# Two 8-wide-head attentions: the tensor engine's code written out, first scores of a half before the last values of the one before, projections at other steps, queries stored in two pieces

**Profile.** The page is one execution under the profiler, slowest core; times in us unless marked ns, Lnnn a source line. Parts: engine busy times, 40 slices in busy tenths (PEclk is TensorE's granted clock), DMA queues, the critical chain, the costliest instruction groups (busy, mean ns, idle before and its releaser), DMA issues.

```text
span 4075.6 us, 77556 instructions
## 1 busy us (share of the span) xinstructions
PE 3714.0 (91%) x26700; PEld 1368.1 (34%) x26704; DVE 1717.2 (42%) x1661; ACT 2599.4 (64%) x2756; POOL 465.7 (11%) x1844
## 2 busy tenths in 40 slices
PE   7999989899989999999999999978888888798989
PEld 4333222333543333333333333331111111355444
DVE  4212211222347777777777777740000000443344
ACT  5888888887335555555555555459999999302321
POOL 1222212121000000000000000002222222100210
PEclk8999999999989999999999999989999999898989
DMA  5223222211211111111111110050101000100000
GB/s 180 83 71 91 71 76 77 77 67 62 72 39 37 41 37 41 37 41 36 42 36 41 38 38 10 1 158 3 36 3 36 3 3 0 40 26 1 0 10 28
DMA packets 109781, 182.10 MB, mean 45 GB/s; under 512 B 23668, under 2 KB 46864, under 8 KB 107376
## 3 DMA queue, kind: packets, MB, share of 16 engines
q1 hardware_dynamic: 109552, 178.74, 14.1%
HBM read 107.13 MB, written 71.57 MB: 44 GB/s over the span
## 4 chain that ended last, share of the span: by engine, by line
PE 69%; ACT 15%; issue 10%; DVE 4%; ACTq 1%; SPq 0%; DMA 0%; DVEq 0%; POOLq 0%; POOL 0%
PE ps L629 17%; PE ps L654 17%; ACT probs L971 14%; PE ps L459 6%; PE ps L447 5%; PE ps L533 3%; PE ps L427 3%; PE ps L424 3%; PE ps L512 2%; PE ps L787 2%; PE ps L798 2%; PE ps L846 2%; PE ps L860 1%; PE ps L519 1%; PE ps L252 1%
## 5 line engine op out<-in xcount | busy, mean ns | idle before, releaser
L971 ACT ACTIVATE probs<-ps 128x1024 f32<-128x1024 f32 x1632 | 1522.7, 1084 | 187.2 <-PE ps L447 187.0
L1068 ACT ACTIVATE probs<-ps 128x1024 f32<-128x1024 f32 x816 | 836.1, 1025 | 593.9 <-PE ps L629 579.4
L1699 DVE TENSOR_TENSOR vbuf<-vbuf,probs 128x1024 f32<-128x1024 f32 (+1 forms) x800 | 972.3, 1223 | 333.4 <-ACT probs L1068 333.4
L459 PE MATMUL ps<-probs,vst 128*32 128x512 f32 x6528 | 888.6, 617 | 140.1 <-ACT probs L971 139.7
L447 PE MATMUL ps<-qz,kst 32*128 32x512 f32 x3264 | 420.5, 503 | 71.9 <-ACT probs L971 53.4
L447 PEld LDWEIGHTS ps<-qz,kst 32*128 32x128 f32 x3264 | 163.6, 184 | 770.2 <-ACT probs L971 346.8
L1527 DVE COPY qs<-ps 128x512 f32<-128x512 f32 (+1 forms) x208 | 141.7, 681 | 661.5 <-PE ps L427 339.4
L1221 POOL CAST kst<-kb 128x128 fp32r x816 | 241.7, 296 | 1428.6 <-PE ps L459 1312.9
L629 PE MATMUL ps<-probs,kb 64*64 64x512 f32 x2560 | 332.3, 589 | 0.0
L1565 DVE COPY work<-ps 128x512 f32 x16 | 11.1, 692 | 699.1 <-PE ps L459 699.1
L629 PE MATMUL ps<-probs,qz 64*64 64x512 f32 x2048 | 267.8, 594 | 6.3 <-issue 6.0
(11 more groups left out here) (364 smaller groups left out, 3051.8 us busy)
## 6 DMA issues: line engine op xcount, KB each, us to landing
kv_scratch<-qs SPq DMA_DIRECT2D x192, 256.0 KB, 2.0
kb<-k_scratch SPq DMA_DIRECT2D x24, 816.0 KB, 7.1
kb<-kv_scratch SPq DMA_DIRECT2D x72, 256.0 KB, 2.9
qz<-kv_scratch SPq DMA_DIRECT2D x64, 256.0 KB, 2.9
k_scratch<-klo SPq DMA_DIRECT2D x24, 512.0 KB, 3.1
vbuf<-in_L_ffn_W SPq DMA_DIRECT2D x32, 256.0 KB, 3.1
klo<-kv_scratch SPq DMA_DIRECT2D x32, 256.0 KB, 2.9
qs<-kv_scratch SPq DMA_DIRECT2D x24, 256.0 KB, 2.9
```

What stands on the lines that cost most here:

```text
L459: mm = pe.matmul(ps[32 * j:32 * j + 32, 6 + half, :], vst[:, r, 32 * j:32 * j + 32], probs[:, r, j * HT:(j + 1) * HT], start=start, stop=stop)
L971: act.activation(probs[:, r, b * T:(b + 1) * T].rearrange("p (h n) -> p h n", h=2), ps[:, 2 * buf:2 * buf + 2, :], ACT.Exp, scale=HD8 ** - ...
L1068: act.activation(pr1[:, (u + 2 * odd) % 4], ps[:, 2 * b:2 * b + 2, :], ACT.Exp, scale=HD64 ** -0.5)\
L1699: dve.tensor_tensor(sum1[0:k, odd, h], sum1[0:k, odd, h], e, ALU.add).then_inc(s["added"], 1)
```

**Old kernel.**

| what | us |
|---|---|
| median of three runs | 4072.26 |
| the profiled execution, its own time | 4077.3 |
| its span in the profile | 4075.6 |
| TensorE busy | 3714.0 (91%) |
| ScalarE busy | 2599.4 (64%) |
| VectorE busy | 1717.2 (42%) |
| GpSimd busy | 465.7 (11%) |

**Computes.**

```python
x = x + _L0_xattn_ref(_layernorm(x), ctx_768, ...)   # 16 heads x 8
x = x + _L0_ffn_ref(_layernorm(x), ...)              # 8 experts
x = x + _L1_xattn_ref(_layernorm(x), ctx_768, ...)   # 16 heads x 64
x = x + _L1_ffn_ref(_layernorm(x), ...)
x = x + _L2_xattn_ref(_layernorm(x), ctx_768, ctx_768, ...)   # 16 heads x 8
...
# one 8-wide attention:
q = (query @ Wq + bq).reshape(B, Nq, H, D).transpose(0, 2, 1, 3)     # D = 8
k = (key_value @ Wk + bk).reshape(B, Nkv, H, D).transpose(0, 2, 1, 3)
v = (key_value @ Wv + bv).reshape(B, Nkv, H, D).transpose(0, 2, 1, 3)
attn = softmax(einsum('bhqd,bhkd->bhqk', q, k) * D ** -0.5)
x = einsum('bhqk,bhkd->bqhd', attn, v).reshape(B, Nq, Cq) @ Wo + bo
```

**Change tried.** In the normal mode (`mode` 0) TensorE's code for both attentions is written out without loops by `straight`; the loops remain for the other mode. In it the first scores of the next half are issued before the last `av` of a half. Layer 0's projections stand at the steps of `JOB_STEPS` (0, 3, 4, 6, 8, 10, 12, 13, ..., 46) where they stood at 0, 1, 3, 5, 7, 9, 11, 12, ..., 46. Keys come back from DRAM in parts of 5, 3 and 5 chunks where they were 5, 4 and 4, and at other times. The queries are stored to DRAM as 32 rows (the first group) and later the other 96, where all went at once.

```diff
+JOB_STEPS = [0] + [3 + k * (ST - RING - 3) // (JOBS - 1) for k in range(JOBS - 1)]
-KPARTS = ((0, 5), (5, 9), (9, NC))
-KWHEN = {6: ((0, 0), (0, 1)), 7: ((0, 2), (0, 3)), 10: ((1, 0), (1, 1)), 11: ((1, 2), (1, 3))}
-KFIRST = KPARTS[-1][0] * (HT // P)
+KPARTS = ((0, 5), (5, 8), (8, NC))
+KWHEN = {0: {6: ((0, 0), (0, 1)), 7: ((0, 2), (0, 3)), 9: ((1, 0), (1, 1)), 10: ((1, 2), (1, 3))},
+         1: {6: ((0, 0), (0, 1)), 7: ((0, 2), (0, 3)), 9: ((1, 0), (1, 1), (1, 2), (1, 3))}}
+QSTORE = {0: 6, 1: 9}
+QLOAD = {0: 8, 1: 11}
+KFIRST = KPARTS[-1][0] * (HT // P) // RING * RING
...
+                def straight():
+
+                    queries_ready(0, 0)
+                    qk(0, TILES[layer], 0)
+                    for gh in range(2 * NG):
+                        g, half = gh // 2, gh % 2
+                        for t in range(ST):
+                            at = gh * ST + t + TILES[layer]
+                            if t + 1 < ST:
+                                qk(half, at + 1, (t + 1) % RING)
+                            elif gh + 1 < 2 * NG:
+                                queries_ready((gh + 1) // 2, 1 - half)
+                                qk(1 - half, at + 1, 0)
+                            if n == 0:
+                                projections1(g, half, [divmod(k, NC) for k in range(JOBS) if JOB_STEPS[k] == t - RING])
+                            av(g, half, at, t % RING, t == 0, t + 1 == ST)
+                            if t == RING - 1 and gh:
+                                denominators(gh - 1, 1 - half)
...
-                if n == 0:
-                    group(first_group, 0)
-                    with pe.Fori(1, NG) as g:
-                        group(g, 0)
-                else:
-                    with pe.Fori(0, NG // 2) as gi:
-                        for par in range(2):
-                            group(gi, par)
+                with pe.If(mode >= 1):
...
+                with pe.Else():
+                    straight()
...
+                dve.wait_ge(s["q_scr"], 32 * (n + 1))
...
-                    if c == (10 if n else 6):
-                        sp.wait_ge(s["q_split"], QSPLIT[layer] + 3)
-                        sp.dma_start(qscr[n], qs[:, :, :].rearrange("p l n -> p (l n)").unsqueeze(1).to_broadcast([P, 2, 2 * T]))\
-                            .then_inc(s["q_scr"], 16)
...
+                    if c == QSTORE[n]:
+                        sp.wait_ge(s["q_split"], QSPLIT[layer] + 3)
+                        queries_out8(n, 0, 32)
+                    if c == QLOAD[n]:
+                        sp.wait_ge(s["q_scr"], 32 * n + 16)
                         queries_in8(n, 0, 0)
+                queries_out8(n, 32, P)
                 stored(n, NC)
...
+            def queries_out8(n, r0, r1):
+
+                parts = qs[r0:r1, :, :].rearrange("p l n -> p (l n)").unsqueeze(1).to_broadcast([r1 - r0, 2, 2 * T])
+                sp.dma_start(qscr[n, r0:r1], parts).then_inc(s["q_scr"], 16)
```

More of the change, by code:

```diff
@@ L409, in attention8, with projections1 @@
                 first_group = 0
-                def projections1(g, half, step):
+                def projections1(g, half, jobs):
                     w = [w64[:, 2 * half + m, :] for m in range(2)]
                     bank = ps[:, 7 - half, :]
-                    m = step // JSTEPS
-                    for c in JOBS_AT[step % JSTEPS]:
+                    for m, c in jobs:
                         c0, wd = CHUNKS[c]
@@ L428, in projections1, with queries_ready, qk, av @@
                         mm.then_inc(s["kv_proj"], 1)
+                def queries_ready(g, half):
+                    pe.wait_ge(s[f"q_in{half}"], g * (16 * G) + 16 * G * (NG * n + 1))
+                def qk(half, t, r):
+                    pe.wait_ge(s["staged"], (t - TILES[layer]) * 2 + STAGED[layer] + 2)
+                    pe.wait_ge(s["exp_done"], (t - TILES[layer]) * 2 + UNITS[layer] + 2)
+                    for j in range(G):
+                        band = slice(32 * j, 32 * j + 32)
+                        mm = pe.matmul(ps[:, (4 * r + j) % (2 * RING), :], kst[band, r, :], qh[band, half, :],
+                                       start=True, stop=True)
+                        if j % 2:
+                            mm.then_inc(s["scores_ready"], 1)
+                def av(g, half, t, r, start, stop):
+                    if start:
+                        pe.wait_ge(s["o_done"], g * 2 + half + SUMS[layer] + 1)
+                        if n == 0:
+                            pe.wait_ge(s["kv_moved"], (g * 2 + half) * JOBS + 1)
+                    pe.wait_ge(s["exp_done"], (t - TILES[layer]) * 2 + UNITS[layer] + 2 + RING)
+                    for j in range(G):
+                        mm = pe.matmul(ps[32 * j:32 * j + 32, 6 + half, :], vst[:, r, 32 * j:32 * j + 32],
+                                       probs[:, r, j * HT:(j + 1) * HT], start=start, stop=stop)
+                    mm.then_inc(s["av_done"], 1)
                 def group(gi, par):
@@ L433, in qk_maxima @@
                         def qk_maxima():
+                            queries_ready(g, half)
                             for j in range(G):
@@ L437, in qk_maxima @@
                             return mm
[L439 to L454, removed]
-                                if n == 0:
[L456 to L464, removed]
+                        maxima(layer, g * 2 + half, G, 2 * ST, qk_maxima)
                         def last_sums():
@@ L475, in last_sums @@
                                     denominators(3, 1)
+                        first = (g * 2 + half) * ST + TILES[layer]
                         if n == 0:
-                            stream_jobs(local + TILES[layer], qk, av, last_sums, lambda step: projections1(g, half, step))
-                        else:
-                            stream(local + TILES[layer], qk, av, last_sums)
+                            stream_jobs(first, lambda t, r: qk(half, t, r), lambda *at: av(g, half, *at), last_sums,
+                                        lambda step: projections1(g, half, [(step // JSTEPS, c) for c in JOBS_AT[step % JSTEPS]]))
+                        else:
+                            stream(first, lambda t, r: qk(half, t, r), lambda *at: av(g, half, *at), last_sums)
+                def straight():
[10 more added lines that the diff above has]
+                                qk(1 - half, at + 1, 0)
+                            if n == 0:
+                                projections1(g, half, [divmod(k, NC) for k in range(JOBS) if JOB_STEPS[k] == t - RING])
+                            av(g, half, at, t % RING, t == 0, t + 1 == ST)
+                            if t == RING - 1 and gh:
+                                denominators(gh - 1, 1 - half)
                 pe.wait_ge(s["v_copied"], CHUNKED[layer] + NVG)
@@ L484, in attention8 @@
                 pe.wait_ge(s["q_split"], QSPLIT[layer] + 3)
-                if n == 0:
-                    group(first_group, 0)
-                    with pe.Fori(1, NG) as g:
-                        group(g, 0)
-                else:
-                    with pe.Fori(0, NG // 2) as gi:
-                        for par in range(2):
-                            group(gi, par)
+                with pe.If(mode >= 1):
+                    if n == 0:
+                        group(first_group, 0)
+                        with pe.Fori(1, NG) as g:
+                            group(g, 0)
+                    else:
+                        with pe.Fori(0, NG // 2) as gi:
+                            for par in range(2):
+                                group(gi, par)
+                with pe.Else():
+                    straight()
                 denominators(2 * NG - 1, 1)
@@ L2006, in attention8 @@
                         .then_inc(s[f"k_scr{c % 2}"], 16)
-                    if c == (10 if n else 6):
-                        sp.wait_ge(s["q_split"], QSPLIT[layer] + 3)
-                        sp.dma_start(qscr[n], qs[:, :, :].rearrange("p l n -> p (l n)").unsqueeze(1).to_broadcast([P, 2, 2 * T]))\
-                            .then_inc(s["q_scr"], 16)
-                    for part, j in KWHEN[c] if c in KWHEN else ():
+                    for part, j in KWHEN[n][c] if c in KWHEN[n] else ():
                         if j == 0:
@@ L2014, in attention8 @@
                         keys_in8(n, 0, j, part)
-                    if c == (12 if n else 8):
-                        sp.wait_ge(s["q_scr"], 16 * (n + 1))
+                    if c == QSTORE[n]:
[3 more added lines that the diff above has]
+                        sp.wait_ge(s["q_scr"], 32 * n + 16)
                         queries_in8(n, 0, 0)
+                queries_out8(n, 32, P)
                 stored(n, NC)
@@ L2021, in attention8 @@
                 queries_in8(n, 0, 1)
+                sp.wait_ge(s["q_scr"], 32 * (n + 1))
                 if n == 0:
```

**Effect.** Faster: a run takes 1.3% less time than it did.

The changed kernel takes 4020.19 us in the median of four runs (4016.62 to 4020.67); the kernel before took 4073.41 in the same comparison. The ratio is 0.9866, with a 95% interval of 0.9849 to 0.9883. The profiled execution took 4020.67 us and its span is 4018.9 us, 56.7 less than before.

What follows compares the result with a forecast made beforehand. TensorE was taken to bound layer 0 and ScalarE layer 2. About 40 us from layer 0 and 13 from layer 2, with starts shifting a microsecond or two either way, made 52 us less: 4020 us, range 4003 to 4042.

Steps and rivals of the forecast that it cites:

- Layer 0's half: Layer 0: a half falls from 116.1 to 110.5 us, 5.5 less, for seven halves; layer 0 gives about 40 us.
- TensorE as the limit: Layer 0: TensorE bounds the half, at 1.56 us a tile and 1.06 us a projection.
- the sum of 25 projections with 1.8 tiles each: Layer 0's half: 25 x (1.8 x 1.56 + 1.06) = 97 us.
- six tiles without a projection and the waits: Layer 0's half: six tiles at ScalarE's pace, 11 us; first projection, denominators and a short wait for their copy, 2.5 us.
- the first, up to its reciprocal: Layer 0's first half: gains some 3 us.
- Layer 2: ScalarE is the limit there and waited 20.7 us for scores, mostly at boundaries; scores ahead give back 13 us.
- the branch: Start of layer 0's halves: the loop's branch is one of three losses of TensorE time, all removed by the change.
- The starts: Starts of the layers: the pieces of queries and keys move them by a microsecond or two, either way.
- The other side: Written-out code's fetching stops TensorE at each half, second query store delays last keys: 4085 us; chance of slower 0.04.

**Why the prediction was right.**

The forecast was 4020 us, a gain of 52 us, and 4020.19 was measured; the gain was 53.2 us in the medians. The mechanism was right. That the two times agree within a microsecond is luck: four executions lay between 4016.62 and 4020.67 us, and several terms missed by a few microseconds in opposite directions.

**The main cause.** A half is one pass over 51 tiles for 512 queries. Two waits at the start of each half were taken away, and they add up to the whole gain: TensorE and ScalarE waiting for each other until the first scores were there, and TensorE's second projection waiting for VectorE's reciprocal. With the first scores put back behind the last values of the half before, and the code still written out, the kernel took 33.0 us more (4053.16 against 4020.19). With the projections put back at their former steps it took 21.7 us more (4041.85), and the new steps alone in the old loops gained 21 us (4056.49 against 4077.72). The two sum to 54.7 us where the gain was 53.2. Writing the code out alone gave a ratio of 0.9997 (0.9987 to 1.0006); it is what the change used to put a half's first scores ahead of the last values of the half before. Whether the loops could have issued them in that order as well was not tried.

**The waits also cost clock.** A wait of 1 to 3 us is not all that was lost. After a turn of layer 0's loop, with TensorE silent for 3.34 us, the granted clock lay at 0.54 over 7 us, and eight value matmuls that take 1.06 us took 1.94; with the scores put back, it lay at 0.52 over 7 us at a boundary of layer 2, where TensorE had waited 1.20 us. After the change it is 1.00 at layer 0's boundary, and the same 6528 value matmuls of both attentions are busy for 872.8 us instead of 888.6. The forecast showed such slow values only after a turn of the loop.

**Layer 0's half: 110.5 us forecast, 109.4 measured.** TensorE as the limit held: it was busy for 713 of the 754 us from 200 us on. So did the sum of 25 projections with 1.8 tiles each: in the fifth half 24 steps from one projection to the next took 92.34 us (530.65 to 622.99), so that 25 come to 96.2 where 97 was forecast. The rest, six tiles without a projection and the waits, came to 13.2 us where 13.5 was forecast. Six halves gave 40.1 us, the first, up to its reciprocal, 1.7 where 3 was forecast, and the last 2.2; the first scores came 2.4 us later. The layer as a whole ended 41.5 us earlier (997.8 to 956.3 us), with 40 forecast.

**Layer 2: 13 us forecast.** The forecast took ScalarE to be the limit there, with 13 us of its wait for scores to be given back. That wait fell from 20.7 to 5.7 us, and a half from 96.7 to 94.4, 16 us for seven of them. From its query projection to its output projection the layer took 11.4 us less (805.0 to 793.6): its first scores came 2.5 us later after the query projection, and the last sum of denominators and the output projection took 1.7 us longer, at a granted clock of 0.84 (3435 to 3446 us) where it was 1.00. Why the clock fell there stays open.

**What was said wrongly: the branch.** The forecast counted the loop's turn among three losses at a half's start, beside late scores and the second projection's wait. It was lost at two of layer 0's seven boundaries only (some 4.5 us each), and the written-out code put a jump of its own in its place: 9.33 us between TensorE's last matmul and the first scores of layer 0, though the staged keys were there more than 5 us before; in the kernel before it was 3.59 us. So the first scores came 2.4 us later, not earlier, in spite of queries and keys that came 3 us sooner. With the two branches swapped, so that the written-out code follows the test, that silence fell to 3.75 us, and about half of what the two layers saved came back as a jump at the end of each attention (5.4 of 11.4 us); the time was 4019.8 us, which is no measurable gain.

**The starts.** The pieces of queries and keys were forecast to move the layers' starts by a microsecond or two. With stores and loads as before, the kernel took 4023.14 us, which the intervals don't tell from 4020.19.

**The other side.** It was feared that the written-out code would stop at each half for its own fetching. It didn't: layer 0's halves follow each other every 109.3 to 109.6 us, though one instruction queue moved 3.42 MB instead of 2.95. Nor did the second store of queries delay the last keys of layer 0: their loads were issued at 67.02 us where it had been 72.53, and GpSimd staged its first tile 3.2 us earlier.

**What stays open.** Traces of kernels whose last part is the same differ there by 4 us; what sets it wasn't looked for. Nor is it shown why the clock fell after some short waits and not after others.

**What to carry to other kernels.**

Where two engines feed each other through a small ring, look at the seam between two passes: issuing the next pass's first producer step before this pass's last consumer step adds no work (26700 matmuls in both pages here) and removed a wait on both engines, here 33 us at 14 seams, seven in each of two layers. When a filler job shares a buffer with an engine that has one long instruction per pass, leave the job's second slot until that instruction is over; the total of the filler work was the same, and its place was worth 21 us. Unrolling was the means to the first of these here, not a gain: alone it gave a ratio of 0.9997, with an interval that holds 1. It saved two turns of a loop in layer 0 but put a jump over the loops' code ahead of each attention.

**What the runs showed of the hardware.**

In these runs TensorE stood still at a jump over a large body of code, and the straight code behind it ran without such stops: from 200 to 956 us of the changed kernel no wait of TensorE that the profile puts down to issue, with nothing found that it waited for, was longer than 0.6 us. With the loops' code between the test and the written-out code, 9.33 us passed before the first scores of layer 0 and 9.21 in layer 2, while nothing that the profile shows was missing; where the code followed the test, 3.75 and 3.38 us, and those ended on GpSimd's staging. At a turn of layer 0's loop TensorE was silent for 3.34 us. The Trainium skill, "Runtime: NRT & Kernel Launch", section "Instruction fetch mechanics", says that a taken branch to code outside the part already loaded must wait for a fetch, and gives this as one reason why kernels prefer full unrolling where possible. The traces agree with the first: between 66 and 79 us the instruction queue that grew moved two packets (0.03 MB) in the changed kernel, and none in the kernel before or with the branches swapped. On the second, unrolling alone gave a ratio of 0.9997 here.

The granted clock fell after silences that were short: at one boundary of layer 2, with the scores put back, a wait of 1.20 us on TensorE was followed by a granted clock of 0.52 from 2890 to 2897 us and by eight value matmuls of 1.94 us instead of 1.06. It did not do so at each of them: at a boundary of layer 0 in the kernel before, after the same 1.20 us (417.50 us), the granted clock was 1.00 from 417 to 424 us and the values took 1.06.
